# Attention 0: the order of fp32 and bf16 products in the shifted scores

**Profiler page.** One profiled execution on the slowest core, in us unless ns is written; L12 is line 12 of the kernel. 1 busy time (PEld: TensorE's weight loads), 2 busy tenths in 40 slices (PEclk: granted clock), 3 DMA queues, 4 the chain that ended last, 5 costly groups with the idle time before them and its releaser, 6 DMA issues.

```text
span 1457.6 us, 29426 instructions
## 1 busy us (share of the span) xinstructions
PE 1349.2 (93%) x11260; PEld 1149.4 (79%) x11260; DVE 1150.8 (79%) x2271; ACT 985.6 (68%) x2174; POOL 809.1 (56%) x794
## 2 busy tenths in 40 slices
PE   1677999999999999999999999799998999996898
PEld 1567999999999999999999998667763455555898
DVE  8999889888888889888889889763357686877464
ACT  5896877887878787878787777531215555573675
POOL 5677556656566566556566444310005676773675
PEclk9899999999999999999999999999998999997899
DMA  3200000100100100100001000045532430106462
GB/s 110 58 9 30 19 20 16 33 6 16 37 2 16 38 10 7 38 15 12 27 16 49 7 2 16 12 135 59 79 68 59 59 67 2 45 2 214 170 237 97
DMA packets 59979, 69.75 MB, mean 48 GB/s; under 512 B 6811, under 2 KB 52091, under 8 KB 59712
## 3 DMA queue, kind: packets, MB, share of 16 engines
q1 hardware_dynamic: 56720, 58.64, 16.1%
q0 software_dynamic: 2944, 9.19, 1.8%
q10 hardware_dynamic: 176, 0.04, 0.0%
HBM read 55.56 MB, written 12.34 MB: 47 GB/s over the span
## 4 chain that ended last, share of the span: by engine, by line
PE 70%; DVE 15%; POOL 6%; issue 3%; DMA 3%; SPq 2%; ACT 1%; POOLq 0%; DVEq 0%; ACTq 0%
PE PC L453 7%; PE SS L419 6%; PE PO L435 5%; PE PA L387 4%; PE B L399 4%; PE PA L364 3%; PE B L1079 3%; PE PA L366 3%; PE B L1570 3%; PE PO L1063 2%; DVE QN L700 2%; POOL WR L816 2%; PE SS L2094 2%; PE PA L1521 2%; PE B L2094 2%
## 5 line engine op out<-in xcount | busy, mean ns | idle before, releaser
L873 POOL TENSOR_TENSOR RB<-YS,M 128x512 bf16<-128x512 f32 x128 | 162.9, 1273 | 256.0 <-DVE YS L726 256.0
L548 ACT ACTIVATE QT<-B,sm 128x256 f32<-128x256 f32 x256 | 131.3, 565 | 166.6 <-PE B L399 166.6
L419 PE MATMUL SS<-QT,KT 128*128 128x256 f32 x512 | 156.0, 399 | 10.5 <-DVE mx L681 10.2
L364 PE MATMUL PA<-WH,XQ 128*128 128x256 f32 x512 | 141.6, 308 | 19.6 <-POOL XQ L804 14.8
L869 POOL TENSOR_TENSOR yy<-vv,half 128x12 f32<-128x12 f32 x64 | 147.3, 2302 | 5.3
L366 PE MATMUL PA<-WL,XQ 128*128 128x256 f32 x512 | 130.7, 287 | 0.0
L1695 ACT ACTIVATE P<-PO,mcf 128x1024 f32<-128x1024 f32 x64 | 71.4, 1115 | 81.7 <-PE PO L1555 81.7
L700 DVE TENSOR_TENSOR QN<-QN,yy 128x512 f32<-128x512 f32 x128 | 123.6, 966 | 1.9 <-POOL yy L869 1.9
L681 DVE TENSOR_REDUCE mx<-SS 128x4 bf16<-128x512 f32 x128 | 88.0, 687 | 44.2 <-PE SS L411 44.2
L693 DVE TENSOR_REDUCE vv<-SQ 128x6 f32<-128x768 f32 x128 | 120.5, 941 | 0.3 <-ACT SQ L580 0.3
L364 PEld LDWEIGHTS PA<-WH,XQ 128*128 128x128 f32 x512 | 99.2, 194 | 20.6 <-issue 15.2
(11 more groups left out here) (349 smaller groups left out, 4360.2 us busy)
## 6 DMA issues: line engine op xcount, KB each, us to landing
W<-in_w SPq DMA_DIRECT2D x16, 1024.0 KB, 6.5
Q<-qsc SPq DMA_DIRECT2D x48, 128.0 KB
WR<-in_wprojT SPq DMA_DIRECT2D x16, 256.0 KB, 3.0
K<-ksc SPq DMA_DIRECT2D x12, 256.0 KB
qsc<-T POOLq DMA_DIRECT2D x8, 384.0 KB, 3.0
X<-in_x SPq DMA_DIRECT2D x4, 512.0 KB, 7.5
CR<-in_xctxT SPq DMA_DIRECT2D x8, 256.0 KB, 2.9
RSM<-rsm_d SPq DMA_DIRECT2D x16, 128.0 KB, 4.1
```

Of the source, the lines that this page charges most:

```text
L364: pe.matmul(PA[:, 256 * k:256 * k + 256], XQ[:, k, c, bs], wh[:, c, 256 * k:256 * k + 256], start=c == 0, stop=False)
L419: pe.matmul(SS[:, 256 * z:256 * z + 256], k[:, 128 * z:128 * z + 128], q[:, 256 * z:256 * z + 256], start=True, stop=False)
L548: a.activation(QT[i % 2][:, o:o + 256], B1[:, o:o + 256], ACT.Identity, bias=col(n + "b"), scale=col(n + "w"))
L873: p.tensor_tensor(RB[i % 2][:], YS[:], M[:], ALU.subtract).then_inc(s_rb, 1)
```

**Starting point.**

| what | value |
|---|---|
| median of three runs | 1454.64 us |
| span of the profiled execution | 1457.6 us |
| TensorE products (PE) busy | 1349.2 us, 93% |
| TensorE weight loads (PEld) busy | 1149.4 us, 79% |
| VectorE (DVE) busy | 1150.8 us, 79% |
| ScalarE (ACT) busy | 985.6 us, 68% |
| GpSimd (POOL) busy | 809.1 us, 56% |
| fp32 products of the shifted scores, line 419 | 512 of 399 ns mean, 156.0 us busy |
| bf16 products with the maxima, line 422 | 512, 219 ns median |
| weight loads of line 422 and of line 419, one | 98 ns and 190 ns median |
| two bf16 products of line 422 in the chain of waits, near 767 us | 0.11 us |

**Task.**

```python
def _gqa(q, k, v):
    scale = 1.0 / np.sqrt(q.shape[-1])
    scores = jnp.einsum('bsghd,btgd->bghst', q, k) * scale
    p = jax.nn.softmax(scores, axis=-1)
    return jnp.einsum('bghst,btgd->bsghd', p, v)
...
core = _gqa(q, k, v).reshape(b, s, nh * d)
...
xout = _gqa(qx, kx, vx).reshape(b, s, nh * d)
cat = jnp.concatenate([core, xout], axis=-1)
```

**Patch.** Before, each half z of the bank was a group of its own: its fp32 product, then its two bf16 products with the maxima. Now both fp32 products come first and the four bf16 products follow. Only the first fp32 product has `start=True` and only the last bf16 product `stop=True`, so the bank is one accumulation group. The signal to ScalarE still comes with the last product. Number, shapes and operands of the products are as before.

```diff
@@ -417,10 +417,10 @@
             pe.wait_ge(s_mx, i + 1)
             for z in range(2):
                 pe.matmul(SS[:, 256 * z:256 * z + 256], k[:, 128 * z:128 * z + 128], q[:, 256 * z:256 * z + 256],
-                          start=True, stop=False)
-                for h in (2 * z, 2 * z + 1):
-                    t = pe.matmul(SS[:, 128 * h:128 * h + 128], m[:, h:h + 1].broadcast_to([128, 128]), negib[:],
-                                  start=False, stop=h % 2 == 1)
+                          start=z == 0, stop=False)
+            for h in range(4):
+                t = pe.matmul(SS[:, 128 * h:128 * h + 128], m[:, h:h + 1].broadcast_to([128, 128]), negib[:],
+                              start=False, stop=h == 3)
             t.then_inc(s_ST, 1)
 
         def pe_weigh(pe, i):
```

**Forecast.** The prediction took TensorE to bound the kernel where the change acts: 7.7 us gained, about 1 us given back, leaving about 6.7 us. 1454.6 - 6.7 = 1447.9 us, stated as 1448.0, between 1445.0 and 1452.5 in 8 of 10 cases.

**Outcome.** Run time stayed within half a per cent, down by 0.39%.

Six runs of the kernel after have a median of 1447.72 us (1443.38 to 1449.39), six of the kernel before 1453.14 us (1451.29 to 1455.78). The ratio is 0.9961 with a 95% interval of 0.9943 to 0.9979, which is about 5.7 us less (0.0039 x 1453.1), with an interval of 3.1 to 8.3 us. The ratio is estimated from all runs and is not quite the quotient of the medians, which lie 5.4 us apart.

What follows compares the result with a forecast made beforehand.

Steps and rivals of the forecast that it cites:

- TensorE bounds the stage: From 300 to 500 us, TensorE was taken as busy for 199.4 of 200 us, with the other engines running beneath it.
- the second fp32 pair would fall from 0.49 to 0.43 us: In the scores of each step, the second fp32 pair follows the first and takes 0.43 us, exposing 0.06 us less.
- four bf16 products in a row would take 0.22 us: The products with the maxima should cost what the four turns cost, equal to two pairs of 0.11 us, adding nothing.
- the feared case: Four maxima products paced by weight loads take 0.39 us, not 0.22; about 1469 us; slower by over 0.3%: chance 0.04.
- a load of 190 ns that does not hide: At the scores, an fp32 weight load hides behind an fp32 product but not short bf16 ones, exposing 0.06 us.
- the 0.3% that the prediction counted as a gain: Threshold on the whole kernel's time: faster by over 0.3% with chance 0.75, within 0.3% with 0.21.
- 128 x 0.06 = 7.7 us: Gain from removing one of two fp32/bf16 switches in each of the 128 steps, where TensorE bounds the step.
- gave back about 1 us: Some early steps wait for VectorE's maxima, 7.9 us between 70 and 300 us; a shorter TensorE only waits longer there.
- VectorE's 20 us of slack in 200: VectorE has over 20 us of slack in 200 us, so shortening the step by one per cent does not meet it.

**Why the prediction was right, and which step of it was mis-sized.**

**The main cause.** In the score products of each of the 128 steps of the first attention, the second fp32 product followed two 128-column bf16 products, and where TensorE was the bound it began 0.056 us late, because its weight load did not fit behind them. The change puts this product right behind the first fp32 product, and the four bf16 products behind both. Each fp32 product leaves a pair of records in the profile. The chain of waits gave the pairs 0.43 and 0.49 us before and gives 0.86 us to all four now; the steady step fell from 6.565 to 6.499 us, and the kernel from 1453.14 to 1447.72 us, ratio 0.9961 (0.9943 to 0.9979).

**That it is the weight load is shown.** Fp32 loads follow one another at 0.11 us, and a 128-column bf16 product lasts 0.055 us. With the bf16 product ahead of the second fp32 pair made twice as long, in the order of before, the pair fell to 0.43 us and the steady step stayed 6.565 us, so 0.05 us of added work per step was free; the kernel took 1452.2 us against 1453.9 us of before (ratio 0.9996, 0.9984 to 1.0007). With the same long product in the order of after, where bf16 follows it, each step paid 0.053 us and the kernel took 1453.2 us.

**That it is the order and not the accumulation flags is shown.** With one accumulation group and the order of before the kernel took 1453.9 us, as before, and the second pair still took 0.49 us. The two belong together in another way: the Trainium skill, "PSUM — Partial Sum Buffer", section "The four PSUM rules", says that the first product of a group clears, for the whole bank, the bits that make a later product add to what is there; by that a second `start=True` ahead of the bf16 products would make the first half's maxima overwrite the scores. No run here shows that.

**That it counts wherever it stands is shown in the steady steps.** With the bf16 turns moved ahead of the fp32 scores, the four fp32 records took 0.92 us again and the step 6.552 us. That kernel's total, 1457.0 us, also holds about 4 us of new waits in the steps of the weight preparation, 87.2 us for twelve against 83.2 us, and is no clean price.

**Step by step.** That TensorE bounds the stage held: it was busy for 199.4 of 200 us before and 199.2 after. That the second fp32 pair would fall from 0.49 to 0.43 us held. That four bf16 products in a row would take 0.22 us held, and with it fell the feared case in which they go at 98 ns each. The prediction spoke of a load of 190 ns that does not hide; that is the length of a load's record, while the loads follow one another at 0.11 us, and only this pace explains why no more than 0.06 us was open.

**How good the number is.** The prediction took 6.7 us off 1454.6 us and came to 1448.0 us; measured were 1447.72 us. That they lie 0.3 us apart is in part luck: six runs of the kernel before have a median of 1453.14 us, and the measured ratio is worth 5.7 us with an interval of 3.1 to 8.3 us. This interval cannot tell 6.7 us from 5.7, and it reaches to both sides of the 0.3% that the prediction counted as a gain.

**The terms that were mis-sized are the number of steps that gain, the gain of one, and what is given back.** The prediction took 128 x 0.06 = 7.7 us, gave back about 1 us for early steps that wait for VectorE's maxima, and concluded that VectorE's 20 us of slack in 200 leave the rest whole. The traces show other terms, and their errors cancel in part. The 100 steady steps gained 6.5 us, 0.065 to 0.066 each. The twelve steps in which the weights of the next group are prepared gained nothing: 82.4 us before and 83.2 us after. In the third group they took 6.84 + 7.00 = 13.85 us before and 6.94 + 6.92 = 13.86 us after; only in the last pair do the two executions differ clearly, 13.13 and 13.85 us, and the four further kernels took 13.75 us or more there. TensorE waits in these steps for another engine. Two of the waits in the third group, one before the change and one after it:

```profile
350.74 0.70 PE L419 MATMUL SS<-QT,KT 128*128 128x256 f32 x2 [0.17 <-DVE mx L681]
```

```profile
342.77 0.40 PE L443 MATMUL PC<-identb,RB 128*128 128x128 bf16 x4 [0.26 <-POOL RB L873]
```

With the two such steps among the first eight, that is 14 steps of 0.06, 0.8 us, that the prediction did not name. The last seven steps between score products, in the drain, took 42.63 and 42.58 us and gained next to nothing too.

What the first eight steps gave or took stays open. They took 71.25 to 72.65 us in the three traces with the order of before and 69.06 to 70.35 us in the three with four fp32 records in a row. But in these three the stage also began later, at 70.9 to 72.2 us of the span and not at 70.4 to 70.7, and TensorE waits for other engines in many of these steps. No trace shows that 1 us was lost, as the prediction had it.

Of the 0.066 us per steady step, 0.056 lies at the scores themselves. Another 0.008 lies in the products of the projection, which take 1.756 us from their first to the first bf16 one before and 1.749 us after. In the run with the turns first they still take 1.749 us, so that only 0.053 us came back. Why they differ stays open.

**What to carry to other kernels.**

Where TensorE is the bound, look in the chain at equal products that take unequal time and at what precedes each: an fp32 product behind a 128-column bf16 product paid 0.05 to 0.06 us here, behind another fp32 product nothing. Put products of one type together, or let a longer one precede the fp32 weight load (here added columns were free in that place; moving a longer product there was not tried), and check that no operand is then needed earlier, for the turns moved ahead brought about 4 us of new waits beside the 0.053 us per step. Count the steps in which another engine ends the wait, and take the gain only from the others: an average slack does not show them.

**What the runs showed of the hardware that was not expected.**

A 256-column bf16 product took 0.11 us where bf16 followed. Put in place of the 128-column product ahead of an fp32 load, it cost nothing in sum: 551.44 us for 84 steps with it and without. That was foreseen. Not foreseen was that products far from the change, those of the projection, took 1.756 us with the order of before and 1.749 us with four fp32 records in a row, in three kernels each. Nor that nearly the same instructions, from the last score product to the end, took 533.1 and 523.4 us in the two profiled executions, at granted clocks of 0.94 and 0.96 between 1000 and 1430 us, so that two single spans could not have sized this change.
